# Selection matrix made by ScalarE instead of VectorE, and row sums added once per group of four batches

## What was changed

`make_pick` moves from VectorE to ScalarE. With c the count, q1 the partition's number plus 1, it computes (c - q1)^2 and then relu(1 - that); partition 0, where c may be 0 or 1, uses (c - 0.5)^2 and relu(1.25 - that). On ScalarE it stands behind `dp_high` and ahead of `root1` in odd iterations, and ahead of `root1_half(0)` for batch 0. On VectorE `dp_low` takes the place of the selection, ahead of the residual. The whole-row sums are added to `own_rows` by VectorE, once per group of four batches (`merge_below`, in iterations 1 and 6), and `spread` has one matmul from batch 2 on.

```diff
+            def make_pick(b):                      # on ScalarE
+                wait(act, "plug_mm", b + 1)
+                wait(act, "pick_done", b)
+                A.activation(apart[:], plug_ps[:], ACT.Square, bias=far_by).then_inc(s["apart_done"], 1)
+                wait(act, "apart_done", b + 1)
+                wait(act, "g_done", 2 * b - 2)
+                A.activation(pick[:, b % 2].rearrange("p j t -> p (j t)"), apart[:], ACT.Relu, bias=near_by, scale=-1.0
+                             ).then_inc(s["pick_done"], 1)
...
             A.mul(w2_s[:], w2_raw, tg[:, 1:2]).then_inc(s["w2_scaled"], 1)
+            make_pick(0)
             root1_half(0)
             dp_high(0)
...
                     dp_high(b + 1)
+                    make_pick(b + 1)
                 if i % 2 == 1 and b + 2 < B:
                     root1(b + 2)
...
-            def make_pick(b):                      # on VectorE
-                wait(dve, "plug_mm", b + 1)
-                wait(dve, "g_done", 2 * b - 2)
-                V.tensor_scalar(pick[:, b % 2].rearrange("p j t -> p (j t)"), plug_ps[:], 1.0, q_next[:, 0:1],
-                                ALU.max, ALU.is_equal).then_inc(s["pick_done"], 1)
...
+            def merge_below(n):                    # on VectorE
+                if n == 0:
+                    dve.wait_ge(s["plug_mm"], 2)
+                wait(dve, "expanded", n + 1)
+                V.tensor_tensor(
+                    own_rows[:, n], own_rows[:, n],
+                    rows_below[:, n].unsqueeze(1).unsqueeze(3).to_broadcast([P, TPB, HI, LO // TPB]),
+                    ALU.add).then_inc(s["merged"], 1)
...
             sums1(0)
-            make_pick(0)
             recip1_half(0)
             dp_low(0)
...
                 if i % 2 == 1 and b + 1 < B:
-                    make_pick(b + 1)
+                    dp_low(b + 1)
                 if i < H:
                     residual(i)
...
                     sums2(i)
-                if i % 2 == 1 and b + 1 < B:
-                    dp_low(b + 1)
                 if i % 2 == 1 and b + 2 < B:
                     recip1(b + 2)
                 if i > 1:
                     finish(i - 2, by_tile=i == H + 1)
                 if i == 5:
+                    wait(dve, "apart_done", 4)
                     V.tensor_copy(inrow_ps[:, LO:], inrow[:, 1]).then_inc(s["inrow_up"], 1)
                     dve.wait_ge(s["inrow_up"], 1)
                     own_part(1, inrow_ps[:, LO:])
+                if i == 1:
+                    merge_below(0)
+                if i == 6:
+                    merge_below(1)
...
             def spread(b):
                 wait(pe, "expanded", b // 4 + 1)
-                wait(pe, "pick_done", b)
+                wait(pe, "apart_done", b)
                 chosen = batch_pick[:, b % 4:b % 4 + 1].to_broadcast([P, P])
-                T.matmul(plug_ps[:], chosen, own_rows[...], start=True, stop=False)
-                T.matmul(plug_ps[...], chosen, rows_below[...], start=False, stop=True).then_inc(s["plug_mm"], 1)
+                if b > 1:
+                    wait(pe, "merged", b // 4 + 1)
+                last = T.matmul(plug_ps[:], chosen, own_rows[...], start=True, stop=b > 1)
+                if b < 2:
+                    last = T.matmul(plug_ps[...], chosen, rows_below[...], start=False, stop=True)
+                last.then_inc(s["plug_mm"], 1)
```

More of the change, by code:

```diff
@@ L33 @@
 XR = 4
-C_DEC, C_CORN, C_Q, C_EPS, C_END = 0, P, 2 * P, 2 * P + QT, 2 * P + QT + 2
+C_DEC, C_CORN, C_Q, C_EPS, C_NEAR, C_END = 0, P, 2 * P, 2 * P + QT, 2 * P + QT + 2, 2 * P + QT + 4
 M_SAME, M_LESS, M_BLOCK, M_RESET, M_SEL, M_TOT, M_END = 0, HI, 2 * HI, 2 * HI + 4 * LO, 2 * HI + 6 * LO, 2 * HI + 6 * LO + 4, 2 * HI + 6 * LO + 4 + P
@@ L59, in build_gated_depool_ffn @@
         eps, eps_sq = con[:, C_EPS:C_EPS + 1], con[:, C_EPS + 1:C_EPS + 2]
+        far_by, near_by = con[:, C_NEAR:C_NEAR + 1], con[:, C_NEAR + 1:C_NEAR + 2]
         msk = sb("msk", [P, M_END], F16)
@@ L142, in build_gated_depool_ffn @@
         pick = sb("pick", [P, 2, TPB, P], F32R)
+        apart = sb("apart", [P, S])
         far = in_sb[:].rearrange("p i c -> p (i c)")
@@ L186, in build_gated_depool_ffn @@
                  "w2_gated", "w2_mean", "w2_ready", "w2_hi_ready", "w2_split", "gb_scaled", "ginit_up", "b2_scaled",
-                 "bias_hi", "bias_split", "lens_read", "ends", "idx", "hots", "counted", "bounds", "own", "inrow", "inrow_up", "inrow_kept", "expanded",
+                 "bias_hi", "bias_split", "lens_read", "ends", "idx", "hots", "counted", "bounds", "own", "inrow", "inrow_up", "inrow_kept", "expanded", "merged",
                  "totals", "flag_in", "flag_set",
-                 "ctx_sqd", "ctx_std", "ctx_r", "u_done", "dp_mm", "dph_done", "dpl_done", "plug_mm",
+                 "ctx_sqd", "ctx_std", "ctx_r", "u_done", "dp_mm", "dph_done", "dpl_done", "plug_mm", "apart_done",
                  "pick_done", "stats1", "std1_s", "s1_done", "xt_hi_done", "xt_lo_done", "a_done", "t_done", "tx_done",
@@ L822, in spread @@
                 wait(pe, "expanded", b // 4 + 1)
-                wait(pe, "pick_done", b)
+                wait(pe, "apart_done", b)
                 chosen = batch_pick[:, b % 4:b % 4 + 1].to_broadcast([P, P])
[L825 to L828, removed]
+                if b > 1:
+                    wait(pe, "merged", b // 4 + 1)
+                last = T.matmul(plug_ps[:], chosen, own_rows[:, b // 4].rearrange("p j h a -> p (j h a)"), start=True,
+                                stop=b > 1)
+                if b < 2:
+                    last = T.matmul(plug_ps[:].rearrange("p (j h a) -> p j h a", j=TPB, h=HI), chosen,
+                                    rows_below[:, 0].unsqueeze(1).unsqueeze(3).to_broadcast([P, TPB, HI, LO // TPB]),
+                                    start=False, stop=True)
+                last.then_inc(s["plug_mm"], 1)
             pe.wait_ge(s["idle_made"], 1)
@@ L915, in far_batch @@
                 chosen = batch_pick[:, bass.ds(b - 4 * n, 1)].to_broadcast([P, P])
[L916 to L919, removed]
+                T.matmul(plug_ps[:], chosen, own_rows[:, n].rearrange("p j h a -> p (j h a)"), start=True, stop=True
+                         ).then_inc(g["spread"], 1)
                 pe.wait_ge(g["xn"], b + 1)
@@ L963, in shape_constants @@
     con[:, C_EPS + 1] = EPS * EPS
+    con[:, C_NEAR] = -(n + 1)
+    con[0, C_NEAR] = -0.5
+    con[:, C_NEAR + 1] = 1
+    con[0, C_NEAR + 1] = 1.25
     hi, b4 = n // 4, n % 4
```

## The program it belongs to

```python
h = rmsnorm(layernorm(x), g_res) @ W_in.T + b_in
h_patch = rmsnorm(ctx, g_init)[..., :256]
# scan over patches: s[t] = a * s[t-1] + u[t]
bidx = cumsum(patch_lens, axis=1) - 1
boundary_mask = zeros(...).at[b, bidx].set(1)
plug = clip(cumsum(boundary_mask, axis=1) - 1, 0, plen - 1)
x = x + tanh(g_xattn) * (s[b, plug] + h)
y = layernorm(x)
x = x + tanh(g_ffn) * (y @ W.T + b + (y @ V) @ C.T)
```

## Baseline

| what | value |
|---|---|
| median time (lowest to highest of 3) | 89.71 us (89.48 to 89.97) |
| the profiled execution: its time, its span | 90.14 us, 88.0 us |
| TensorE, VectorE, GpSimd, ScalarE busy | 90%, 87%, 73%, 59% |
| shares of the chain that ended last: TensorE, VectorE, ScalarE | 54%, 24%, 7% |
| window 53.00 to 61.40 (one batch): TensorE, VectorE, GpSimd, ScalarE busy | 8.40, 8.17, 7.57, 5.68 us |
| VectorE's selection, 128x512 (L480, at 13.04) | 0.73 us |
| building one group's row sums on VectorE, 128x512 (L538, at 42.07) | 0.69 us |
| VectorE's low part of the scanned patches, `dp_lo`, 128x256 (L472) | 0.41 us |
| a ScalarE pass over 128x512 (L305, at 13.62) | 0.62 us |

### Its profile

How to read it: one execution, slowest core, us unless ns; L and a number is a source line. 1 busy time by engine, 2 the same in 40 slices (tenths; PEclk the granted TensorE clock), 3 DMA queues, 4 the chain that set the end, 5 groups by cost and what they waited for, 6 DMA issues and landing times.

```text
span 88.0 us, 1866 instructions
## 1 busy us (share of the span) xinstructions
PE 78.9 (90%) x602; PEld 70.1 (80%) x602; DVE 76.8 (87%) x180; ACT 51.6 (59%) x132; POOL 63.8 (73%) x61
## 2 busy tenths in 40 slices
PE   4993899999699999999989999999999999998900
PEld 1262768678599999899969998999899989897800
DVE  1279899999989999999999999899989796999820
ACT  0699919865996739673946396649753343333000
POOL 6302954699999998999698969988999672855000
PEclk9999999999999999999999999999999999999997
DMA  1999999999998960392303030303030320023351
GB/s 13 304 379 388 390 408 406 400 408 404 408 389 327 332 261 11 35 345 97 119 0 119 11 119 0 119 0 119 18 113 0 119 90 29 36 90 119 123 183 62
DMA packets 6827, 16.05 MB, mean 182 GB/s; under 512 B 896, under 2 KB 1408, under 8 KB 6816
## 3 DMA queue, kind: packets, MB, share of 16 engines
q1 hardware_dynamic: 6384, 15.44, 46.7%
q10 hardware_dynamic: 432, 0.47, 2.1%
HBM read 11.71 MB, written 4.19 MB: 181 GB/s over the span
## 4 chain that ended last, share of the span: by engine, by line
PE 54%; DVE 24%; ACT 7%; issue 6%; DMA 4%; DVEq 0%; ACTq 0%
PE a_ps L750 17%; PE b_ps L803 17%; PE t_ps L778 7%; PE g_ps L790 6%; DVE x_sb L433 5%; DVE bn L411 4%; DMA first_sb<-in_first 4%; DVE out_sb L457 3%; PE dp_ps L813 3%; PE plug_ps L825 2%; DVE pick L480 1%; PE plug_ps L826 1%; ACT L336 1%; DVE dp_lo L472 1%; DVE x1t_lo L437 1%
## 5 line engine op out<-in xcount | busy, mean ns | idle before, releaser
L690 POOL TENSOR_TENSOR xt_lo<-in_sb,xt_hi 128x512 fp32r<-128x512 f32 x16 | 20.6, 1292 | 10.7 <-ACT xt_hi L305 5.6
L685 POOL TENSOR_TENSOR out_sb<-x_sb,second_sb 128x512 f32<-128x512 f32 x16 | 20.7, 1291 | 4.3 <-DVE x_sb L433 4.3
L695 POOL TENSOR_TENSOR t_sb<-t_sb,in_sb 128x512 f32<-128x512 f32 x15 | 19.4, 1292 | 0.7 <-ACT t_sb L314 0.7
L328 ACT CAST x1t_hi<-t_ps 128x512 fp32r<-128x512 f32 x16 | 9.4, 588 | 17.9 <-PE t_ps L778 17.9
L750 PE MATMUL a_ps<-w_hi,xt_hi 128*128 128x256 f32 x60 | 18.6, 310 | 0.0
L803 PE MATMUL b_ps<-w_hi,x1t_hi 128*128 128x256 f32 x62 | 17.4, 281 | 0.0
L803 PE MATMUL b_ps<-w_lo,x1t_hi 128*128 128x256 f32 x62 | 17.2, 277 | 0.0
L803 PE MATMUL b_ps<-w_hi,x1t_lo 128*128 128x256 f32 x62 | 17.2, 277 | 0.0
L750 PE MATMUL a_ps<-w_hi,xt_lo 128*128 128x256 f32 x60 | 16.8, 280 | 0.0
L750 PE MATMUL a_ps<-w_lo,xt_hi 128*128 128x256 f32 x60 | 16.7, 279 | 0.0
L314 ACT ACTIVATE t_sb<-a_ps,s 128x256 f32<-128x256 f32 x30 | 12.5, 467 | 3.3 <-PE a_ps L750 2.0
(11 more groups left out here) (119 smaller groups left out, 160.7 us busy)
## 6 DMA issues: line engine op xcount, KB each, us to landing
in_sb<-in_x SPq DMA_DIRECT2D x16, 512.0 KB, 9.1
out_x<-out_sb SPq DMA_DIRECT2D x15, 256.0 KB, 2.1
ctx_sb<-in_ctx SPq DMA_DIRECT2D x8, 256.0 KB, 7.5
second_sb<-in_second SPq DMA_DIRECT2D x1, 384.0 KB, 6.3
first_sb<-in_first ACTq DMA_DIRECT2D x1, 258.0 KB, 3.1
gb_sb<-in_gain_bias SPq DMA_DIRECT2D x1, 256.0 KB, 5.3
out_x<-out_sb SPq DMA_DIRECT2D x2, 128.0 KB, 2.9
con<-in_consts ACTq DMA_DIRECT2D x1, 131.0 KB, 4.8
```

The lines of the kernel that those rows point to most:

```text
L328: A.copy(x1t_hi[:, i % 2], t2_ps[:]).then_inc(s["hi2"], 1)
L685: G.tensor_tensor(out_sb[:, i], x1_sb[:, i % 3], b2_b.unsqueeze(1).to_broadcast([P, 2, D]), ALU.add).then_inc(s["x1b_done"], 1)
L690: G.tensor_tensor(xt_lo[:, i % XR], xt_sb[:, i], xt_hi[:, i % XR].bitcast(F32), ALU.subtract).then_inc(s["xt_lo_done"], 1)
L695: G.tensor_tensor(t_sb[:, i % TR], t_sb[:, i % TR], x_sb[:, i], ALU.add).then_inc(s["tx_done"], 1)
```

## Measured

The kernel now needs 3.1% more time.

| | before | after |
|---|---|---|
| median time | 89.59 us | 92.66 us (91.90, 92.08, 93.23, 95.15) |
| ratio after / before, 95% interval | | 1.031 (1.020 to 1.041) |
| the profiled execution: time, span | 90.14, 88.0 us | 92.08, 90.2 us |
| mean granted clock of TensorE in it | 0.993 | 0.981 |
| TensorE, VectorE, ScalarE busy | 78.9, 76.8, 51.6 us | 79.4, 74.4, 61.2 us |

The ratio leaves out one execution of the changed kernel, the one of 95.15 us, in which the clock was lowest (0.959). In absolute terms the ratio means 2.7 us more than before.

A forecast was written before the change was run, and what follows sets the result against it. TensorE at full clock was taken to bound the middle, VectorE and ScalarE most of the first 24 us; 0.6 + 1.0 + 0.75 - 1.3 = about 1.1 us more, 90.8 us, range 89.2 to 91.9 with 8 chances in 10.

The forecast's parts named there:

- The start: Up to batch 1's residual: two ScalarE passes add 0.6 us, dp_low waiting for ScalarE's copy another 1.0 us.
- The merge ahead of batch 4: Before batch 4's spread: merge costs 0.4 to 0.6 us, 0.75 us net after 0.5 us back at second group's row sums.
- The saved matmuls: Batches 2 to 7: the spread's second matmul leaves TensorE's chain six times, 0.21 us each, about 1.3 us saved.
- The steady batches: ScalarE has idle time for the selection, no stall; taking 0.73 us off VectorE gains nothing by itself where TensorE leads.
- The way to the other side: Merge ends in time, ScalarE catches up before batch 1's copy: 88.9 us; chance of faster by over 0.5%: 0.17.

## Review

### Why the prediction was right in direction and too small in size

**The main cause.** Moving the selection of batches 0 and 1, the first two of eight, to ScalarE, with the subtraction `dp_low` moved up into the place of batch 1's selection on VectorE, makes the whole loss. At that time ScalarE and VectorE set the pace. The selection of batch 0 holds up ScalarE's queue, `dp_low` holds up VectorE by waiting for a copy by ScalarE, and the residual of batch 1 (the sum that TensorE transposes next) starts at 24.72 instead of 23.02 us, so that TensorE idles 1.83 us instead of 0.79. Behind that idle time TensorE's granted clock falls from 1.00 to 0.50 (2.4 to 1.2 GHz), and the next 12 matmuls take 2.56 us instead of 1.39. Shown both ways: the changed kernel with those two selections back on VectorE, and the subtraction of batch 1 back at its old place, took 89.07 us, 0.989 of the kernel before, instead of 1.031; the kernel before with that part alone took 92.25 us in the one execution that kept the clock and 94.0 to 95.2 us in the four with a lower mean clock.

**The start (predicted 1.6 us, measured 1.70).** I said that the two ScalarE passes of batch 0 would move the chain by 0.6 us, and the subtraction `dp_low` ahead of batch 1's residual, waiting for a ScalarE copy, by another 1.0. Both came out: the root of the first statistics starts 0.67 us later, and putting the subtraction alone back moved the residual by 1.1 us. (The residual starts 1.70 us later by the clock of the two traces, 1.8 us later counted from the end of the first spread.) That run also showed more than the prediction had: it took 91.94 us, 1.021 of the kernel before, with the clock at 1.00 around the start, and TensorE waited another 1.07 us for the residual of the next tile.

**The step that failed: a shift at the start was priced as a shift and nothing more.** I took TensorE's work at the full clock, as the profile before showed it, and added the 1.6 us; the sum has no term for a fall of the clock behind the added idle time. The changed kernel's trace has another 1.62 us there, all of it from the clock: the shift is 1.68 us at the transposes of tile 1 and 3.30 us at those of tile 2. Filling the idle time with seven matmuls on zeros kept the clock at 1.00 and regained 1.6 us at that place, of which 1.4 us lasted (91.53 us in all; 1.021 of the kernel before instead of 1.031). The Trainium skill's page "TensorE: Matmul & The Clock Gate" (Part 1: The HAM clock gate) says that full rate is something that activity earns, and that an idle TensorE falls back to 1.2 GHz. By that rule, the trace agrees: 0.50 of the full clock behind a stretch with 0.55 us of work in 2. The 0.79 us of idle time in the kernel before was no warning by itself: the clock stayed at 1.00 there.

**The merge ahead of batch 4 (predicted 0.75 us net, measured 1.1).** I said that the merge (the addition of the whole-row sums on VectorE) would make TensorE wait, and that 0.5 us would come back at the stretch before, where VectorE builds the second group's row sums and TensorE waited for it. TensorE waits 1.42 us, and about 0.3 us came back: the shift is 3.14 us at the transposes of tile 3, 2.62 us at those of tile 6 (44.63 before, 47.25 after; a saved matmul of 0.21 us is in it), and 4.04 us at the spread of batch 4. From tile 3 on it grows by 0.9 us, although one matmul of 0.21 us fell away: 1.1 us. I had priced the merge at 0.4 to 0.6 us; it took 0.82 and 1.31 us.

**The saved matmuls (predicted 1.3 us, seen as such).** I said that six second matmuls of the spread, 0.21 us each, would come off TensorE's chain. From the spread of batch 4 to VectorE's last step the shift shrinks from 4.04 to 3.20 us, four times 0.21. With the merges alone in the kernel before, the ratio was 0.996 (0.992 to 1.000): saving and wait about cancel, as these two terms would have it.

**The steady batches (predicted: no stall from ScalarE, no gain from VectorE's relief).** No stall is right: from 50.30 to 78.38 us the chain of the changed kernel stays on TensorE. Ahead of that, from 37.32 to 44.85 us, it runs over six GpSimd operations in a row, where it ran over TensorE and VectorE before; that cost nothing, as the shift shrank there. Whether the relief gains is not settled, but two comparisons hint at it. With the two first selections on VectorE and the rest of the change the ratio is 0.989 (0.984 to 0.994), with the merges alone 0.996 (0.992 to 1.000). And without merges, all eight selections on ScalarE took 90.96 and 91.08 us where the clock kept 1.00, the first two alone 92.25 us (one execution). But in the trace of the kernel with the ratio 0.989 VectorE's last step starts at 83.68 us, against 83.67 before.

The terms as they came out on the chain: 1.68 (start) + 1.62 (clock) + 1.1 (merge) - 1.3 (six matmuls) = 3.1 us, against 3.20 seen at VectorE's last step. Without the clock's term the sum would be 1.5 us, and the forecast of 1.1 would have been 0.4 us too low, from the start (0.1) and the merge (0.35).

**The way to the other side** that I named, VectorE's relief letting the merge end in time and ScalarE catching up before batch 1's copy, did not happen: VectorE idled 1.37 us for that copy, and TensorE waited 1.42 us for the merge. It took the removal of the two early selections from ScalarE to make the kernel faster.

### What to carry to other kernels

An operation that repeats for every batch has two prices: one in the steady state and one in the ramp, where other engines lead. Look up each engine's idle time at the first instances before moving the operation to it, and keep the first ones where they were if that differs. And when a change adds idle time ahead of TensorE, price what follows also at half the clock, from rows of the same matmuls at either level, as a case of its own: here one and the same program ran with the fall in some executions and without it in others.

### What the runs showed of the hardware

- One fall of the clock cost more than the idle time that was added: 1.62 us behind a gap that had grown by 1.04 us, to 1.83 us. Whether it falls varies between executions of one kernel: with the selections on ScalarE and no merges, two executions kept 1.00 (about 91.0 us), two had 0.98 (about 92.2 us) and one 0.96 (94.56 us). The length of the gap alone does not decide it: in that last execution the clock fell already behind a wait of 0.72 us ahead of the first gather, and the changed kernel kept 1.00 behind a wait of 0.74 us at the same place.
- The merge, a 16-bit addition with both inputs in SBUF, and GpSimd's 128x512 operations shut each other out. In the changed kernel's trace, one merge ran from 26.15 to 27.46 us while a GpSimd instruction ended at 26.91, the other from 48.96 to 49.78 while one ended at 49.23: both end 0.55 us after GpSimd's. The GpSimd instruction behind the second took 1.62 instead of 1.30 us. With the merges alone in the kernel before, the second merge found no GpSimd instruction running and took 0.69 us. The Trainium skill's page "SBUF — State Buffer" (SBUF: two separate sides) describes a pair of ports that VectorE and GpSimd lock in turn for a whole instruction; the trace agrees.
- ScalarE's two passes of the selection take 0.69 and 0.72 us. Its copies of the same 128x512, which do not wait for each other, overlap by 0.1 us and start 0.51 us apart; the second pass of the selection, which waits for the first, starts 0.03 us after it ends. Together they hold the queue for about 1.4 us.
